# Loads of x, Wk, Wq and the quantised weights laid out in one run a partition

**Profile.** One profiled execution on the slowest core, in us unless ns is written; L12 is line 12 of the kernel. 1 busy time (PEld: TensorE's weight loads), 2 busy tenths in 40 slices (PEclk: granted clock), 3 DMA queues, 4 the chain that ended last, 5 costly groups with the idle time before them and its releaser, 6 DMA issues.

```text
span 1298.0 us, 20753 instructions; the slowest of 8 cores (1294.3 to 1298.0 us)
## 1 busy us (share of the span) xinstructions
PE 1263.2 (97%) x6700; PEld 579.8 (45%) x6700; DVE 699.3 (54%) x1445; ACT 670.8 (52%) x1056; POOL 311.5 (24%) x264
## 2 busy tenths in 40 slices
PE   5999999999999999999999999999999999999998
PEld 2444444444444444444444444445544444444454
DVE  2236555643444566234755673597426634745885
ACT  2233126543210367436853794576448747954774
POOL 0124443567744337230205200001100000010010
PEclk9999999999999999999999999999999999999999
DMA  8965755888864346876507259215875010494024
GB/s 260 191 199 142 234 163 147 236 236 226 318 225 123 123 115 219 248 178 263 194 1 266 69 127 198 55 66 163 228 210 179 1 65 1 109 190 91 1 98 163
DMA packets 71672, 205.21 MB, mean 158 GB/s; under 512 B 9400, under 2 KB 18184, under 8 KB 67472
## 3 DMA queue, kind: packets, MB, share of 16 engines
q1 hardware_dynamic: 46448, 124.91, 30.0%
q0 software_dynamic: 24832, 78.78, 24.8%
q10 hardware_dynamic: 288, 0.20, 0.1%
HBM read 175.65 MB, written 46.17 MB: 171 GB/s over the span
## 4 chain that ended last, share of the span: by engine, by line
PE 83%; DVE 4%; ACT 4%; DMA 3%; issue 3%; POOL 3%; SPq 1%; DVEq 0%; ACTq 0%; POOLq 0%
PE ps L588 23%; PE ps L603 17%; PE ps L466 9%; PE ps L492 8%; PE ps L454 8%; PE ps L625 6%; PE ps L520 6%; POOL POOLT L1329 1%; DMA POOLT<-wq 1%; DMA POOLT<-sc_t 1%; PE ps L393 1%; PE ps L556 1%; PE ps L442 1%; PE ps L631 1%; PE ps L633 1%
## 5 line engine op out<-in xcount | busy, mean ns | idle before, releaser
L588 PE MATMUL ps<-POOLT 128*128 128x512 bf16 x1536 | 343.0, 379 | 0.0
L588 PEld LDWEIGHTS ps<-POOLT 128*128 128x128 bf16 x1536 | 146.2, 98 | 180.3 <-issue 10.9
L603 PE MATMUL ps<-POOLT 128*128 128x512 bf16 x1024 | 223.7, 379 | 0.0
L1190 ACT ACTIVATE POOLT<-ps,SM 128x512 bf16<-128x512 f32 x192 | 131.2, 683 | 139.9 <-PE ps L588 139.6
L1130 ACT ACTIVATE POOLT<-POOLT,CF 128x512 bf16<-128x512 bf16 x192 | 154.7, 807 | 42.1 <-DVE POOLT L872 41.5
L896 DVE TENSOR_TENSOR POOLT<-POOLT 128x512 bf16<-128x512 bf16 x192 | 88.1, 459 | 158.0 <-ACT POOLT L1190 157.6
L603 PEld LDWEIGHTS ps<-POOLT 128*128 128x128 bf16 x1024 | 99.9, 98 | 120.8 <-issue 0.9
L872 DVE TENSOR_TENSOR POOLT<-POOLT 128x512 bf16<-128x512 bf16 x192 | 131.5, 685 | 29.1 <-ACT POOLT L1148 29.1
L908 DVE SCALAR_TENSOR_TENSOR POOLT<-ps,SM,POOLT 128x512 f32<-128x512 f32 x128 | 95.7, 748 | 59.8 <-PE ps L603 59.8
L520 PE MATMUL ps<-POOLT 128*128 128x512 bf16 (+3 forms) x640 | 125.4, 351 | 0.0
L625 PE MATMUL ps<-POOLT 128*128 128x512 bf16 x512 | 121.0, 379 | 2.6 <-ACT POOLT L1168 2.6
(11 more groups left out here) (130 smaller groups left out, 1313.9 us busy)
## 6 DMA issues: line engine op xcount, KB each, us to landing
POOLT<-qw_t SPq DMA_DIRECT2D x48, 512.0 KB, 4.9
POOLT<-sc_t SPq DMA_DIRECT2D x48, 512.0 KB, 6.0
POOLT<-weffs SPq DMA_DIRECT2D x24, 1024.0 KB, 8.9
POOLT<-xt SPq DMA_DIRECT2D x16, 1024.0 KB, 10.6
x1s<-POOLT POOLq DMA_DIRECT2D x16, 1024.0 KB, 8.0
POOLT<-x1s SPq DMA_DIRECT2D x8, 2048.0 KB, 10.2
POOLT<-x1s POOLq DMA_DIRECT2D x8, 2048.0 KB, 15.0
out<-POOLT POOLq DMA_DIRECT2D x28, 512.0 KB, 3.4
```

What stands on the lines that cost most here:

```text
L588: m = e.matmul(ps[b], FW[0][c][:, o * 128:(o + 1) * 128], FHB[t][c], start=c == 0, stop=c == EC - 1)
L603: m = e.matmul(ps[b], FW[1][c][:, o * 128:(o + 1) * 128], FY[t][c], start=c == 0, stop=c == EC - 1)
L1190: e.activation(FY[t][o], bank["y1", g, n, t, o], AF.Identity, bias=fbc(wt, o), scale=1.0).then_inc(a_y, 1)
```

**Starting point.**

- time, median of 3 runs: 1411.47 us
- lowest and highest of the 3: 1302.21 and 1447.27 us
- profiled execution, time: 1299.8 us
- its span on the slowest core: 1298.0 us
- spans of the 8 cores: 1294.3 to 1298.0 us
- mean granted TensorE clock of the 8 cores: 0.994 to 0.997
- TensorE matmul busy: 1263.2 us (97%)
- VectorE, ScalarE, GpSimd busy: 54%, 52%, 24%
- DMA: 205.21 MB in 71672 packets, mean 158 GB/s

**Reference program.**

```python
q = einsum('bte,fe->btf', X, Wq) + bq
k = einsum('bte,fe->btf', X, Wk) + bk
v = einsum('bte,fe->btf', X, Wv) + bv
scores = einsum('bie,bje->bij', q, k) / sqrt(1024)     # j > i: -inf
x = layernorm(X + einsum('bij,bje->bie', softmax(scores, axis=-2), v))
h = x
for blk in range(3):
    y = qlora(h, 2 * blk)          # h @ w.T + bias + (h @ la.T) @ lb.T
    y = gelu(layernorm(y))         # w = (q / 7.5 - 1) * scale of its group of 16
    h = qlora(y, 2 * blk + 1) + h
return layernorm(x + h)
```

**Change tried.** On the host, x is laid out so that a load of one tile of 512 tokens reads 16 KB in one run for each partition (before: eight runs of 2 KB), and the residual's load 8 KB. Row block o of Wk and the first half of the same rows of Wq stand side by side, 6 KB a partition, and come in one transfer of 768 KB (before: 4 KB and 2 KB in two transfers). The second half of Wq comes in two transfers of four row blocks, 8 KB a partition (before: eight transfers of 2 KB). A row block of quantised weights and its scales come in one transfer of 8 KB a partition (before: two of 4 KB). The staging places in SBUF and the waits follow: the first load of x waits for the last transfer of Wk with Wq, no longer for the second half of Wq; the loads of Wv wait for all casts of the first half.

```diff
-    xt = din("xt", [NSEQ, E, T], F32)
-    wq = din("wq", [E, E], F32)
-    wk = din("wk", [E, E], F32)
+    xs_h = din("xs_h", [NSEQ, 4, 128, EC * TT], F32)
+    kq_h = din("kq_h", [EC, 128, 1536], F32)
+    q2_h = din("q2_h", [2, 128, 2048], F32)
-    qw_t = din("qw_t", [6, E, E], I32)
-    sc_t = din("sc_t", [6, E, E], F32)
+    qs_h = din("qs_h", [6, EC, 128, 2 * E], I32)
...
-        QST = [[f32v(A_V + o * 1024 + h * 512, 512) for o in range(EC)] for h in range(2)]
-        KST = [f32v(A_H + o * 1024, 1024) for o in range(EC)]
+        KQ = [f32v(A_H + o * 1536, 1536) for o in range(EC)]
+        Q2 = [f32v(A_H + 12288 + i * 2048, 2048) for i in range(2)]
+        KST = [f32v(A_H + o * 1536, 1024) for o in range(EC)]
+        QST = [[f32v(A_H + o * 1536 + 1024, 512) for o in range(EC)],
+               [f32v(A_H + 12288 + o * 512, 512) for o in range(EC)]]
...
             def cast_q(h, o):
-                w.wait_ge(dma_wq[h][o], 16)
+                if h == 0:
+                    w.wait_ge(dma_wk[o], 16)
+                else:
+                    w.wait_ge(dma_wq2[o // 4], 16)
...
             def load_x(seq, ic):
-                e.dma_start(out=XT3[ic], in_=xsrc[seq][:, :, ic * TT:(ic + 1) * TT]).then_inc(
-                    dma_x[ic], 16)
+                e.dma_start(out=XT3[ic], in_=xs_h[seq, ic]).then_inc(dma_x[ic], 16)
...
-            w.wait_ge(dma_wq[1][0], 16)
+            w.wait_ge(dma_wk[7], 16)
             load_x(0, 0)
-            w.wait_ge(dma_wq[1][5], 16)
+            w.wait_ge(dma_wq2[1], 16)
             load_x(0, 1)
...
             for o in range(EC):
-                e.dma_start(out=KST[o], in_=wk[o * 128:(o + 1) * 128, :]).then_inc(dma_wk[o], 16)
-                e.dma_start(out=QST[0][o], in_=wq[o * 128:(o + 1) * 128, halves[0]]).then_inc(
-                    dma_wq[0][o], 16)
-            for o in range(EC):
-                e.dma_start(out=QST[1][o], in_=wq[o * 128:(o + 1) * 128, halves[1]]).then_inc(
-                    dma_wq[1][o], 16)
+                e.dma_start(out=KQ[o], in_=kq_h[o]).then_inc(dma_wk[o], 16)
+            for i in range(2):
+                e.dma_start(out=Q2[i], in_=q2_h[i]).then_inc(dma_wq2[i], 16)
             w.wait_ge(dma_x[1], 16)
             for o in range(EC):
-                if o % 2:
-                    w.wait_ge(v_wq, o // 2 + 1)
-                else:
-                    w.wait_ge(a_wq, 9 + o // 2)
+                w.wait_ge(v_wk, 8)
+                w.wait_ge(a_wq, 8)
+                if o > 3:
+                    w.wait_ge(a_wq, 5 + o)
+                    w.wait_ge(v_wq, o - 3)
                 e.dma_start(out=VST[o], in_=wv_t[o * 128:(o + 1) * 128, :]).then_inc(dma_wk[o], 16)
...
             def load_dq(k):
                 s, a = k % 2, place(k)
-                rows = slice(k % 8 * 128, k % 8 * 128 + 128)
-                e.dma_start(out=DQI[a], in_=qw_t[k // 8, rows, :]).then_inc(dma_q[s], 16)
-                e.dma_start(out=DQS[a], in_=sc_t[k // 8, rows, :]).then_inc(dma_s[s], 16)
+                e.dma_start(out=DQIS[a], in_=qs_h[k // 8, k % 8]).then_inc(dma_q[s], 16)
...
-                e.dma_start(out=RG[g].rearrange("p (c t) -> p c t", t=TT),
-                            in_=xsrc[seq][:, 4 * h:4 * h + 4, ic * TT:(ic + 1) * TT]).then_inc(
-                                dma_r[g], 16)
+                e.dma_start(out=RG[g], in_=xs_h[seq, ic, :, h * 2048:(h + 1) * 2048]).then_inc(
+                    dma_r[g], 16)
```

More of the change, by code:

```diff
@@ L214, in build_program @@
         WQ = [b16v(A_DQ + o * 512, 1024) for o in range(EC)]
-        QST = [[f32v(A_V + o * 1024 + h * 512, 512) for o in range(EC)] for h in range(2)]
-        KST = [f32v(A_H + o * 1024, 1024) for o in range(EC)]
+        KQ = [f32v(A_H + o * 1536, 1536) for o in range(EC)]
[3 more added lines that the diff above has]
+               [f32v(A_H + 12288 + o * 512, 512) for o in range(EC)]]
         XT = [[b16v(A_XT + s * 2048 + c * 256, 512) for c in range(EC)] for s in range(4)]
-        XT3 = [b16v(A_XT + s * 2048, 4096).rearrange("p (c t) -> p c t", t=TT)
-               for s in range(4)]
-        xsrc = [xt[s].rearrange("(c p) t -> p c t", p=128) for s in range(NSEQ)]
+        XT3 = [b16v(A_XT + s * 2048, 4096) for s in range(4)]
         LA = [b16v(a, 1024) for a in A_LORAS]
@@ L228, in build_program @@
         DQI = [i32v(a, 1024) for a in A_DQS]
+        DQIS = [i32v(a, 2048) for a in A_DQS]
         DQF = [f32v(a, 1024) for a in A_DQS]
@@ L278, in build_program @@
         dma_wk = [sem(f"dma_wk{o}") for o in range(EC)]
-        dma_wq = [[sem(f"dma_wq{h}{o}") for o in range(EC)] for h in range(2)]
+        dma_wq2 = [sem(f"dma_wq2{i}") for i in range(2)]
         dma_bv = sem("dma_bv")
@@ L283, in build_program @@
         dma_q = [sem(f"dma_q{s}") for s in range(2)]
-        dma_s = [sem(f"dma_s{s}") for s in range(2)]
         dma_weff = [sem(f"dma_weff{s}") for s in range(2)]
@@ L685, in vector_program @@
                     for o in range(1, EC, 2):
-                        w.wait_ge(dma_wq[1][o], 16)
+                        w.wait_ge(dma_wq2[o // 4], 16)
                         e.tensor_copy(WQ[o][:, halves[1]], QST[1][o]).then_inc(v_wq, 1)
@@ L1289, in background @@
                     w.wait_ge(g_q, k + 1)
-                    w.wait_ge(dma_s[s], 16 * (k // 2 + 1))
                     if k < NDQA:
@@ L1572, in host_shared @@
     bv_h = np.ascontiguousarray(np.broadcast_to(f32(L0_attn_bv)[None, :], (128, E)))
-    qw_t = np.ascontiguousarray(np.asarray(L0_ffn_qweights, np.int32).transpose(0, 2, 1))
+    qw_t = np.asarray(L0_ffn_qweights, np.int32).transpose(0, 2, 1)
     sc_t = np.ascontiguousarray(np.repeat(f32(L0_ffn_scales), 16, axis=2).transpose(0, 2, 1))
+    qs_h = np.ascontiguousarray(np.concatenate([qw_t, sc_t.view(np.int32)], axis=2).reshape(
+        6, EC, 128, 2 * E))
     la_h = np.ascontiguousarray(f32(L0_ffn_lora_a))
@@ L1588, in host_shared @@
         axis=1).astype(ml_dtypes.bfloat16))
-    return dict(wq=np.ascontiguousarray(f32(L0_attn_Wq)),
-                wk=np.ascontiguousarray(f32(L0_attn_Wk)), wv_t=wv_t, bv_h=bv_h,
-                qw_t=qw_t, sc_t=sc_t, la_h=la_h, lb_h=lb_h, cf_h=cf_h, cb_h=cb_h)
+    wq, wk = f32(L0_attn_Wq), f32(L0_attn_Wk)
+    kq_h = np.ascontiguousarray(np.concatenate([wk, wq[:, 0:512]], axis=1).reshape(EC, 128, 1536))
+    q2_h = np.ascontiguousarray(wq[:, 512:1024].reshape(2, 4, 128, 512).transpose(
+        0, 2, 1, 3).reshape(2, 128, 2048))
+    return dict(kq_h=kq_h, q2_h=q2_h, wv_t=wv_t, bv_h=bv_h,
+                qs_h=qs_h, la_h=la_h, lb_h=lb_h, cf_h=cf_h, cb_h=cb_h)
 def kernel(**inputs):
@@ L1601 @@
     for core in range(8):
-        xtc = np.ascontiguousarray(X[2 * core:2 * core + 2].transpose(0, 2, 1))
-        in_maps.append(dict(shared, xt=xtc))
+        xc = X[2 * core:2 * core + 2].reshape(NSEQ, 4, TT, EC, 128).transpose(0, 1, 4, 3, 2)
+        in_maps.append(dict(shared, xs_h=np.ascontiguousarray(xc).reshape(NSEQ, 4, 128, EC * TT)))
     res = run_bass_kernel_spmd(nc, in_maps, core_ids=list(range(8)))
```

**After the run.** New time over old: 1.0022, so close to no change.

The changed kernel takes 1303.45 us (median of 21 runs) against 1300.23 us for the kernel before (median of 21 runs). The ratio is 1.0022, with a 95% interval of 1.0013 to 1.0031: slower by about 3 us, where 5 us less had been forecast. The median of 1411.47 us in the table further up came from three executions, two of which were disturbed by a lower clock on one die; the ratio leaves such executions out.

A forecast was written before the change was run, and what follows sets the result against it. TensorE, busy for 97% of the span, was taken as the bound, so loads help only where it waits. An earlier landing (4 to 5 us) plus idle gone (1 to 2), less 1, gave about 5 us: 1295 us, range 1286 to 1306.

The forecast's parts named there:

- The step that failed first: TensorE's larger waits include none on x, Wv or quantised weights, so their new layouts should be worth next to nothing.
- The second step: Product of Wk and Wq at the start: faster loads save about 5 us of 1300, 9 us at most.
- The first term: Start: 6 KB runs raise about 255 GB/s to about 310; last piece lands some 4 to 5 us earlier.
- The second term: Start: the idle stretch from 28 to 30 us, with half clock behind it, may go, giving 1 to 2 us more.
- The third: Start: second half of Wq in pieces of 1 MB, with x beside it, costs 1 us, taken off.
- the danger that the prediction had named: Start: second half of Wq comes late, its first cast waiting for 1 MB; TensorE idles at half clock: 1308 us.
- no change beyond 2%: Whole kernel: within 2% given 0.92, faster by over 2% 0.04, slower by over 2% 0.04.

**Why the prediction was wrong.**

It forecast 5 us less, by faster loads of Wk and Wq, and the kernel became about 3 us slower (1.0022, 1.0013 to 1.0031).

**The main cause: blocks of quantised weights reach GpSimd later or are begun later, and VectorE, ScalarE and TensorE stand in order behind it.** The loss lies in the new layouts of x and of the quantised blocks: with both put back, and Wk and Wq left as changed, the kernel took 1300.43 us, 1.0000 (0.9990 to 1.0010) times the kernel before. Two mechanisms are seen. The joint transfer of weights and scales lets the conversion begin only when the whole 1 MB is there: in the first layer of the second feed-forward block the mean core lost 1.9 us and the worst 3.2. The kernel before with nothing changed but that the conversion waits for the scales too lost 1.3 us in that layer and took 1302.40 us (1.0016). With the quantised part put back in the changed kernel the layer took 62.6 us again, against 64.4 with the change and 62.5 before. And x's new layout, with its long runs, holds up a block that is issued right behind a tile of x, around 300 us: with that layout alone, on the kernel before, its scales landed 13.7 us after issue instead of 7.4, TensorE waited up to 4.6 us on a core for a bank that ScalarE frees only after a piece of GpSimd's, and the kernel took 1304.40 us (1.0039). In the changed kernel itself the joint block in that place landed after 10.6 us, and the stretch behind the second sequence's h took 0.8 us longer.

**The step that failed first** was: no wait on x or on the quantised weights is among TensorE's larger waits, so their layouts should be worth next to nothing. That holds for a gain only. A wait missing from TensorE's list may stand on an engine two steps away with little slack left. The trace of the kernel before showed the chain: in that feed-forward layer VectorE waited 2.6 to 10.2 us for GpSimd on the eight cores (5.3 on the mean), and GpSimd itself for its loads. With the change VectorE's wait rose to 11.8 us on the mean, 6.5 us more, and the layer took 1.9 us longer: the slack covered a part of the delay, and the rest reached TensorE.

**The second step, about 5 us at the start, was mis-sized.** It added up an earlier landing of Wk with the first half of Wq (4 to 5 us, by a rate of 310 GB/s in place of 255), an idle stretch that would go (1 to 2 us), and 1 us taken off for the second half of Wq in pieces of 1 MB. The first term's mechanism was there: on the slowest cores the engines moved 277 GB/s up to 26 us, where they had moved 253 up to 29 us, and the last piece landed at 26.45 us instead of 29.09. That is 2.6 us, and 1.8 on the mean of the eight cores, not 4 to 5. The second term did not come: TensorE still stood idle, now from 30 to 32 us. The third was too small, and it is the danger that the prediction had named: the first cast of Wq's second half waits for 1 MB, stands in ScalarE's order ahead of four evictions, and on every core TensorE waited 2.6 to 3.1 us there, on four of them with the granted clock at 0.50 behind it. With the second half in eight transfers again the first matmul of h came at 47.0 us instead of 49.1, so the pieces of 1 MB cost 2.1 us. That ate the whole gain: on the mean core the first matmul of h had come at 48.6 us before. The 0.6 us that are left at the second tile of h (63.2 against 63.8) came with x's new layout, whose first tiles landed 15.2 us after issue in place of 18.5: with Wk and Wq alone the second tile began at 64.7 us, with x's layout new beside them at 63.6.

**The third was to reckon one core.** The time is that of the slowest of eight. In the changed kernel the mean core took 1296.8 us and the slowest 1301.1, averaged over the executions behind the ratio; in the kernel before, in three later series, 1295.2 to 1295.7 us and 1297.5 to 1298.4. So about half of the 3 us is a longer mean and half is spread: a late block hits some cores and not others.

**What was right:** no change beyond 2%, a time inside the range of 1286 to 1306 us, and no gain in time from the layouts of x and the quantised weights (that of Wv is not changed).

**What stays open.** How the loss divides between x and the quantised blocks is not shown. With the quantised part alone put back the kernel still took 1301.91 us, 1.0018 (1.0008 to 1.0027), which noise does not separate from the whole change's 1.0022 (1.0013 to 1.0031), and no run put x alone back. The parts do not add up either: x alone gives 1.0039 and the conversion's wait 1.0016, yet the whole change 1.0022. One reason can be read: right behind a long tile of x the joint transfer was complete after 10.6 us, the second of two transfers only after 12.5 to 14.5, so joining the two gives back there a part of what it costs later. Why x's long runs cost 0.39% alone and, with the new Wk and Wq beside them, only 0.18% is not shown. That it is the length of x's packets that delays a block was read from landings and packet times; no run changed the packets of x without changing its layout.

**What to carry to other kernels.**

Before joining two transfers, look at who starts on the first one: a joint transfer lands with its last byte, and a consumer in an in-order queue passes the delay on to engines that never touch that data. Before making one stream's runs longer, list what else is in flight on the DMA engines, and which of it has no slack; a more efficient load of data that nobody waits for can take time from data that somebody does. For a time that is the slowest of several cores, read all cores' spans: a change that moves the mean core little can move the spread as much.

**What the runs showed that was not expected.**

- Two transfers of 512 KB that take 4 KB out of every 8 KB of DRAM cost more than two of the same size that lie in one piece each: 1.0041 (1.0028 to 1.0055) times the kernel before against 1.0018 (1.0008 to 1.0027), with landings in the feed-forward stretch of 5.5 and 6.5 us after issue against 4.9 and 5.8.
- Longer runs saved DMA time (the queue with the tiles of x went from 35.5% to 29.8% of the engines' first 95 us) and cost kernel time.
- Long runs for one kind of x's loads and short ones for the other gained nothing over both long: 1.0058 (1.0041 to 1.0075) against 1.0039 (1.0026 to 1.0052); the 2 KB loads then landed up to 19.4 us after issue between 200 and 300 us, before at most 14.8.
- One wait moved ahead of GpSimd's conversion cost 6.4 us (1304.94 to 1311.38) in the changed kernel with two transfers a block, and about 2 us in the kernel before (1.0016).
- On a core whose TensorE did nothing from 30 to 32 us, between the two halves of the first product, the granted clock was 0.68 and then 0.50 in the next two stretches of 2 us, and 64 matmuls took 15.66 us instead of 13.97. All eight cores waited there for 2.6 to 3.1 us, and only four show the lower clock behind it.
